# A fused vision-text layer on one core: another order of the same stages on every engine

## What was changed

The list ORDER is replaced by another one. It has the same stages with the same indices; the positions and shifts differ, and with them which image each stage works on in a step. All instructions of the stages and all their waits stay as they are. Both lists run over 69 steps (the lowest shift is -5 in both). The diff, cut to its beginning and end:

```diff
         ORDER = [
-            ("vq", -2, -1), ("outq", -3, 2), ("outcast", -3, 2), ("grow", -2, 0), ("quant", -2, 4),
-            ("project", -3, -1), ("prq", -3, -1), ("score", -2, 5), ("share", -2, 1), ("sum", -2, 2),
-            ("pick", -4, 1), ("alpha", -2, 2), ("vconv", -2, -1), ("residual", -3, -1), ("weigh", -2, 0),
-            ("stats2", -3, -1), ("below", -2, 3), ("embed", -1, -1), ("quot", -2, 3), ("mean2", -3, -1),
...
-            ("qzload", -1, 2), ("value", -2, 4), ("silu", -3, 2), ("square", -1, 2), ("mmU", -3, 3),
-            ("power", -1, 2), ("expo", -1, 1), ("copyp", -2, 5), ("score", -1, 4), ("value", -2, 5),
-            ("v", -1, -1), ("gate", -3, 2), ("silu", -3, 3), ("outcast", -2, 1), ("expo", -1, 2),
-            ("sum", -1, 1), ("low", -1, 0), ("alpha", -1, 1), ("mmG", -3, 3),
+            ("r_score", -4, -1), ("low", -3, 4), ("mmG", -5, 7), ("r_biased", -4, -1), ("weigh", -3, 3),
+            ("qkq", -2, 5), ("turnp", -3, 3), ("alpha", -3, 5), ("conv", -2, 2), ("r_pairs", -4, -1),
+            ("down", -5, 5), ("top", -2, 0), ("act", -5, 6), ("gate", -5, 7), ("grow", -3, 4),
...
+            ("power", -2, 1), ("quant", -2, 3), ("outq", -3, 2), ("qzload", -2, 2), ("v", -2, -1),
+            ("silu", -4, 0), ("vq", -2, -1), ("u", -2, 0), ("outcast", -3, 2), ("r_weight", -4, -1),
+            ("project", -3, -1), ("peak", -2, 2), ("square", -2, 0), ("top", -2, 3), ("prq", -3, -1),
+            ("vconv", -2, -1), ("below", -2, 2), ("mmU", -4, 1), ("silu", -4, 1), ("peak", -2, 3),
+            ("gate", -4, 0), ("residual", -3, -1), ("u", -2, 1), ("expo", -2, 0), ("quot", -2, 2),
+            ("square", -2, 1), ("stats2", -3, -1), ("mean2", -3, -1), ("expo", -2, 1), ("below", -2, 3),
+            ("embed", -1, -1), ("embed_h", -1, -1), ("score", -2, 4), ("mmG", -4, 1), ("sum", -2, 0),
...
+            ("copyp", -2, 2), ("pick", -4, 6), ("score", -1, 0), ("qzload", -1, 1), ("grow", -2, 3),
+            ("mmU", -4, 8), ("qk", -1, 5), ("quant", -1, 0),
         ]
```

More of the change, by code:

```diff
@@ L305, in fused_layer @@
         ORDER = [
-            ("vq", -2, -1), ("outq", -3, 2), ("outcast", -3, 2), ("grow", -2, 0), ("quant", -2, 4),
-            ("project", -3, -1), ("prq", -3, -1), ("score", -2, 5), ("share", -2, 1), ("sum", -2, 2),
-            ("pick", -4, 1), ("alpha", -2, 2), ("vconv", -2, -1), ("residual", -3, -1), ("weigh", -2, 0),
-            ("stats2", -3, -1), ("below", -2, 3), ("embed", -1, -1), ("quot", -2, 3), ("mean2", -3, -1),
-            ("top", -2, 4), ("u", -2, 3), ("txtload", -1, -1), ("quant", -2, 5), ("act", -4, 1),
@@ L311, in fused_layer @@
[L311 to L350, removed]
@@ L351, in fused_layer @@
-            ("mmG", -3, 2), ("copyw", -3, -1), ("peak", -1, 3), ("turnp", -2, 5), ("store", -5, -1),
-            ("qzload", -1, 2), ("value", -2, 4), ("silu", -3, 2), ("square", -1, 2), ("mmU", -3, 3),
-            ("power", -1, 2), ("expo", -1, 1), ("copyp", -2, 5), ("score", -1, 4), ("value", -2, 5),
-            ("v", -1, -1), ("gate", -3, 2), ("silu", -3, 3), ("outcast", -2, 1), ("expo", -1, 2),
-            ("sum", -1, 1), ("low", -1, 0), ("alpha", -1, 1), ("mmG", -3, 3),
+            ("r_score", -4, -1), ("low", -3, 4), ("mmG", -5, 7), ("r_biased", -4, -1), ("weigh", -3, 3),
@@ new lines, in fused_layer @@
+            ("qkq", -2, 5), ("turnp", -3, 3), ("alpha", -3, 5), ("conv", -2, 2), ("r_pairs", -4, -1),
+            ("down", -5, 5), ("top", -2, 0), ("act", -5, 6), ("gate", -5, 7), ("grow", -3, 4),
+            ("r_top_pairs", -4, -1), ("peak", -2, 0), ("score", -2, 1), ("share", -3, 5), ("silu", -5, 8),
+            ("copyp", -3, 3), ("value", -3, 2), ("pick", -5, 7), ("outcast", -3, 0), ("quant", -2, 1),
+            ("below", -2, 0), ("mmG", -5, 8), ("weigh", -3, 4), ("value", -3, 3), ("low", -3, 5),
@@ new lines, in fused_layer @@
+            ("act", -5, 7), ("grow", -3, 5), ("top", -2, 1), ("turnp", -3, 4), ("down", -5, 6),
+            ("r_take_pairs", -4, -1), ("gate", -5, 8), ("r_penalty", -4, -1), ("weigh", -3, 5), ("pick", -5, 8),
+            ("outq", -3, 1), ("r_masked", -4, -1), ("act", -5, 8), ("copyp", -3, 4), ("outcast", -3, 1),
+            ("score", -2, 2), ("down", -5, 7), ("value", -3, 4), ("quant", -2, 2), ("quot", -2, 0),
+            ("mmU", -4, 0), ("top", -2, 2), ("peak", -2, 1), ("r_top", -4, -1), ("below", -2, 1),
@@ new lines, in fused_layer @@
+            ("turnp", -3, 5), ("power", -2, 0), ("score", -2, 3), ("down", -5, 8), ("r_take", -4, -1),
+            ("quot", -2, 1), ("mmG", -4, 0), ("copyp", -3, 5), ("value", -3, 5), ("result", -5, -1),
+            ("power", -2, 1), ("quant", -2, 3), ("outq", -3, 2), ("qzload", -2, 2), ("v", -2, -1),
+            ("silu", -4, 0), ("vq", -2, -1), ("u", -2, 0), ("outcast", -3, 2), ("r_weight", -4, -1),
+            ("project", -3, -1), ("peak", -2, 2), ("square", -2, 0), ("top", -2, 3), ("prq", -3, -1),
@@ new lines, in fused_layer @@
+            ("vconv", -2, -1), ("below", -2, 2), ("mmU", -4, 1), ("silu", -4, 1), ("peak", -2, 3),
+            ("gate", -4, 0), ("residual", -3, -1), ("u", -2, 1), ("expo", -2, 0), ("quot", -2, 2),
+            ("square", -2, 1), ("stats2", -3, -1), ("mean2", -3, -1), ("expo", -2, 1), ("below", -2, 3),
+            ("embed", -1, -1), ("embed_h", -1, -1), ("score", -2, 4), ("mmG", -4, 1), ("sum", -2, 0),
+            ("down", -4, 0), ("r_part0", -4, -1), ("sum", -2, 1), ("r_rest", -4, -1), ("alpha", -2, 0),
@@ new lines, in fused_layer @@
+            ("alpha", -2, 1), ("r_part1", -4, -1), ("r_part2", -4, -1), ("quant", -2, 4), ("spread2", -3, -1),
+            ("norm2", -3, -1), ("share", -2, 0), ("score", -2, 5), ("chosen", -4, -1), ("txtload", -1, -1),
+            ("top", -2, 4), ("copyw", -4, -1), ("mmU", -4, 2), ("quant", -2, 5), ("split2", -3, -1),
+            ("silu", -4, 2), ("peak", -2, 4), ("share", -2, 1), ("gate", -4, 1), ("pick", -4, 1),
+            ("stats", -1, -1), ("mmG", -4, 2), ("u", -2, 2), ("power", -2, 2), ("mean", -1, -1),
@@ new lines, in fused_layer @@
+            ("spread", -1, -1), ("turn2", -3, 0), ("copy2", -3, 0), ("mmU", -4, 3), ("square", -2, 2),
+            ("store", -5, -1), ("act", -4, 1), ("turn2", -3, 1), ("quot", -2, 3), ("copy2", -3, 1),
+            ("pick", -4, 2), ("down", -4, 1), ("gate", -4, 2), ("silu", -4, 3), ("low", -2, 0),
+            ("norm", -1, -1), ("low", -2, 1), ("top", -2, 5), ("route", -3, -1), ("split", -1, -1),
+            ("act", -4, 2), ("logit", -3, -1), ("lmax", -3, -1), ("expo", -2, 2), ("u", -2, 3), ("turn", -1, 0),
@@ new lines, in fused_layer @@
+            ("power", -2, 3), ("mmG", -4, 3), ("below", -2, 4), ("copy", -1, 0), ("below_max", -3, -1),
+            ("peak", -2, 5), ("square", -2, 3), ("sum", -2, 2), ("quot", -2, 4), ("gate", -4, 3),
+            ("turn", -1, 1), ("alpha", -2, 2), ("grow", -2, 0), ("expo", -2, 3), ("copy", -1, 1),
+            ("weigh", -2, 0), ("mmU", -4, 4), ("qk", -1, 0), ("u", -2, 4), ("mmG", -4, 4), ("power", -2, 4),
+            ("pick", -4, 3), ("below", -2, 5), ("silu", -4, 4), ("gate", -4, 4), ("mmU", -4, 5),
@@ new lines, in fused_layer @@
+            ("grow", -2, 1), ("act", -4, 3), ("qkq", -1, 0), ("gates", -3, -1), ("qk", -1, 1), ("sum", -2, 3),
+            ("imgload", 0, -1), ("share", -2, 2), ("weigh", -2, 1), ("down", -4, 2), ("qk", -1, 2),
+            ("mmG", -4, 5), ("qkq", -1, 1), ("silu", -4, 5), ("alpha", -2, 3), ("qkq", -1, 2), ("qk", -1, 3),
+            ("r_ratio", -3, -1), ("mmU", -4, 6), ("qk", -1, 4), ("pick", -4, 4), ("quot", -2, 5),
+            ("square", -2, 4), ("u", -2, 5), ("turnp", -2, 0), ("qkq", -1, 3), ("low", -2, 2), ("expo", -2, 4),
@@ new lines, in fused_layer @@
+            ("gate", -4, 5), ("silu", -4, 6), ("mmU", -4, 7), ("qkq", -1, 4), ("share", -2, 3),
+            ("r_exp", -3, -1), ("down", -4, 3), ("copyp", -2, 0), ("silu", -4, 7), ("sum", -2, 4),
+            ("r_sum", -3, -1), ("act", -4, 4), ("square", -2, 5), ("r_inverse", -3, -1), ("grow", -2, 2),
+            ("alpha", -2, 4), ("low", -2, 3), ("turnp", -2, 1), ("pick", -4, 5), ("down", -4, 4),
+            ("conv", -1, 0), ("qzload", -1, 0), ("conv", -1, 1), ("power", -2, 5), ("weigh", -2, 2),
@@ L356, in fused_layer @@
+            ("expo", -2, 5), ("value", -2, 0), ("mmG", -4, 6), ("copyp", -2, 1), ("act", -4, 5), ("sum", -2, 5),
+            ("value", -2, 1), ("gate", -4, 6), ("share", -2, 4), ("outq", -2, 0), ("turnp", -2, 2),
+            ("copyp", -2, 2), ("pick", -4, 6), ("score", -1, 0), ("qzload", -1, 1), ("grow", -2, 3),
+            ("mmU", -4, 8), ("qk", -1, 5), ("quant", -1, 0),
         ]
```

## The program it belongs to

```python
h = concat(patchify(x) @ W.T + b + pos_emb, txt)        # 64 images, 121 + 128 tokens, D = 192
n = layernorm(h)
qkv = fq(n @ fq_weight(w_qkv).T + b_qkv)                # fake-quantized, 12 heads of 16
p = log_int_softmax(fq(q @ k.T / 4))                    # integer exponent, result a power of two
h = h + fq(fq(p @ v) @ fq_weight(w_proj).T + b_proj)
n = layernorm(h)
w = top-4-of-16 routing weights of softmax(n @ gate_w + gate_b), 4 of 8 groups kept
h = h + sum over e of w_e * ((silu(n @ Wu_e + bu_e) * (n @ Wg_e + bg_e)) @ Wd_e + bd_e)
      + the shared expert (as an expert with weight 1)
```

## Baseline

| what | value |
|---|---|
| time, median of 3 | 3656.51 us |
| the profiled execution's own time | 3656.18 us |
| its span | 3654.5 us |
| TensorE busy | 3400.6 us (93%) |
| VectorE busy | 3419.2 us (94%) |
| ScalarE busy | 3154.3 us (86%) |
| GpSimd busy | 871.2 us (24%) |
| mean granted TensorE clock | 0.991 |

### Profiler output for the unedited kernel

How to read it: one execution, slowest core, us unless ns; L and a number is a source line. 1 busy time by engine, 2 the same in 40 slices (tenths; PEclk the granted TensorE clock), 3 DMA queues, 4 the chain that set the end, 5 groups by cost and what they waited for, 6 DMA issues and landing times. The chain is left out here.

```text
span 3654.5 us, 98125 instructions
## 1 busy us (share of the span) xinstructions
PE 3400.6 (93%) x30764; PEld 2895.3 (79%) x30764; DVE 3419.2 (94%) x10283; ACT 3154.3 (86%) x6224; POOL 871.2 (24%) x1647
## 2 busy tenths in 40 slices
PE   0158999999999999999999999999999999999999
PEld 0137888888888888888888888888888888888888
DVE  0579999999999999999999999999999999999995
ACT  0079999999999999999999999999999999999992
POOL 2022222222222222222222222222222222222220
PEclk9978999999999999999999999999999999999999
DMA  4100001000100000010000001000100000000000
GB/s 86 34 20 20 22 18 26 25 18 22 26 25 16 25 24 21 20 25 25 18 23 25 25 16 25 25 19 21 26 25 16 24 24 25 16 25 25 20 15 8
DMA packets 158083, 85.77 MB, mean 23 GB/s; under 512 B 52411, under 2 KB 155330, under 8 KB 157570
## 3 DMA queue, kind: packets, MB, share of 16 engines
q1 hardware_dynamic: 157570, 79.50, 8.9%
HBM read 54.89 MB, written 12.24 MB: 18 GB/s over the span
## 5 line engine op out<-in xcount | busy, mean ns | idle before, releaser
L1138 PE MATMUL pU<-x2T,UG 128*128 128x250 f16 x8704 | 1226.9, 270 | 0.1
L1138 PEld LDWEIGHTS pU<-x2T,UG 128*128 128x128 f16 x8704 | 818.4, 97 | 118.1 <-DVE work L983 0.8
L1162 PE MATMUL pY<-WD,work 128*128 128x192 f32 (+1 forms) x4352 | 812.9, 329 | 0.1
L1162 PEld LDWEIGHTS pY<-WD,work 128*128 128x128 f32 (+1 forms) x4352 | 691.4, 188 | 8.2 <-DVE work L988 0.4
L922 DVE SCALAR_TENSOR_TENSOR work<-work,cst 128x249 f32<-128x249 f32 (+1 forms) x1536 | 669.2, 490 | 11.7 <-issue 7.0
L593 ACT ACTIVATE work<-work,alpha 128x249 f32<-128x249 f32 (+1 forms) x1536 | 645.9, 502 | 1.3 <-DVE alpha L934 1.1
L577 ACT ACTIVATE work<-a,room 128x249 bf16<-128x249 int8 (+1 forms) x1536 | 644.0, 501 | 0.2 <-POOL room L520 0.2
L1138 PE MATMUL pU<-x2T,UGB 67*128 67x250 f16 x2176 | 592.7, 272 | 0.0
L602 ACT ACTIVATE passing<-pX,cst 128x512 int16<-128x512 int16 (+3 forms) x768 | 476.6, 680 | 4.8 <-PE pX L1090 4.8
L902 DVE TENSOR_REDUCE rmax<-a 128x4 f32<-128x996 int8 (+1 forms) x384 | 452.0, 1177 | 25.7 <-ACT a L568 25.2
L943 DVE SCALAR_TENSOR_TENSOR work<-work 128x996 bf16<-128x996 bf16 (+1 forms) x384 | 453.5, 1181 | 0.2 <-issue 0.2
(11 more groups left out here) (206 smaller groups left out, 5488.8 us busy)
## 6 DMA issues: line engine op xcount, KB each, us to landing
img<-in_x_dram SPq DMA_DIRECT2D x896, 23.5 KB
img<-in_x_dram SPq DMA_DIRECT2D x768, 21.4 KB
qz<-qb SPq DMA_DIRECT2D x768, 15.6 KB, 1.8
h<-in_txt_dram SPq DMA_DIRECT2D x64, 96.0 KB, 1.9
out_dram<-yout SPq DMA_DIRECT2D x64, 96.0 KB
out_dram<-yout SPq DMA_DIRECT2D x64, 90.8 KB
WD<-in_L_ffn_Wd_dram SPq DMA_DIRECT2D x1, 1536.0 KB
work<-in_L_ffn_Wu_dram SPq DMA_DIRECT2D x2, 512.0 KB
```

What stands on the lines that cost most here:

```text
L1138: a = mm(pU[:, s, q * EVEN:(q + 1) * EVEN], weights, x2T[i % 2][0:w, m, 0:EVEN], start=m == 0, stop=m == BLOCKS - 1)
L1162: a = mm(pY[0:n, t * 256:t * 256 + D], (act_[k % 2] if k else up[0])[:, c:c + n], WD[:, e, :], start=k == 0 and t == 0, stop=e == E - 1, s ...
```

## Timing with the edit

Change in run time: -1.4%.

The kernel after takes 3603.42 us (median of 4 runs, 3602.18 to 3604.12) against 3656.05 us for the kernel before, measured beside it: a ratio of 0.9855, 95% interval [0.9844, 0.9867].

A forecast was written before the change was run, and what follows sets the result against it. The prediction took VectorE and TensorE as both full, leaving only idle time, dependent neighbours and the ends to win: 3656.5 - 20 (some 0.3 us a period over 64 images) + 6 (drain) = about 3643 us, range 3615 to 3670.

The forecast's parts named there:

- VectorE is idle only some 0.4 us of a period: Steady stretch: VectorE is busy 992.08 of 1000 us; a third of its idle 0.4 us a period might go.
- Dependent neighbours, 0.2 us a period: On VectorE, five pairs of dependent neighbours become three, at about 0.11 us each: 0.2 us a period less.
- A longer drain, 6 us: End of the run: the last image's FFN has less of its predecessor's behind it; 6 us more.
- The strongest way to be slower: TensorE waits for the one pX buffer, 0.4 us a period; with longer drain about 3685 us; slower: chance 0.23.
- The direction: Whole kernel: faster by over 0.2% at 0.53, within 0.2% at 0.24, slower by over 0.2% at 0.23.

## Looking back

### Why the gain was larger than forecast

**The cause.** The kernel before had two engines full at once, and each lost time of its own in every image, at a period of 52.9 us: TensorE's weight load stood 0.75 us at the first scores because the transfer of qz (the copy of q that they read) had not landed, and VectorE lost about a microsecond to collisions with GpSimd's casts and to dependent neighbours, that is, instructions that follow directly on the one whose result they need. The new list takes away the wait and most of the collisions, and the period is 52.2 us. Neither alone is worth much, which four kernels show:

| | TensorE waits for qz | it does not |
|---|---|---|
| old list | 3656 us | 3645.6 us (q and k projected in turns, so that the load starts earlier) |
| new list | 3647.9 us (first group's load put behind the second's) | 3603.4 us |

From the upper left corner, each against runs of the kernel before beside it, a step to the right is worth 10 us, a step down 7 us, both together 53 us. That is what two limits in turn look like: whichever is removed alone, the other holds the pace. In the new list VectorE has room (51.6 us of work in a period of 52.17), and a wait of 0.74 us per image, put back, costs 44.5 us over 64 images.

**What of VectorE's part was shown.** In the old list without the wait, cutting GpSimd's casts of q, k, v and the attention output to a sliver took off about 27 us, with VectorE's order untouched: its work fell from 52.5 to 51.9 us per image and its idle time did not fall. The same cut in the new list changed nothing (3602.0 against 3603.4 us), as VectorE does not set the pace there. Moving five dependent pairs apart in the old list without the wait took off 18 us (3645.6 to 3627.1). The two were not run together, so they can't be added, and the last 16 us between the kernel with cut casts and the kernel after were not taken apart. The pairs were still in that kernel, and one collision too: VectorE's bitwise AND over 996 int16 columns, six an image, took 695 ns on average there and 667 in the kernel after. One of the six took 0.81 us, beside two GpSimd operations that were not cut, and that is some 9 us over 64 images; whether they are paid was not tried.

**VectorE is idle only some 0.4 us of a period, and the change can win only that, the time between neighbours, and the ends.** This step of the forecast failed. It took a busy share of 99% as a floor. VectorE's work per image fell from 52.5 to 51.6 us with not one instruction less, because the busy time held stretches: an addition of 16 columns took 358 ns in the old list and 144 in the new one. The stretch beside GpSimd was 0.93 us per image and is 0.25, so it makes up some 0.7 us of the 0.9 that the work lost.

**Dependent neighbours, 0.2 us a period.** The forecast counted five such pairs on VectorE in the old list and three in the new one, at 0.11 us each. Right in kind and about the right size per pair: in the old list without the wait, taking five apart gave 18 us, 18 / 64 = 0.28 us per image, net of a new collision (a sum of four columns, 0.47 us in place of 0.16); with that 0.31 us added back it is 0.12 us a pair. With the wait still there the same edit made the kernel 5.6 us slower. The term could not be had by itself, and the prediction had no term for what held it back. Its count also missed a sixth pair of the old list, the stages power and expo of unit 4.

**The wait for qz was left out of the sum.** This is the missing term. The page before showed it: 35.6 us of TensorE's idle time ahead of the scores, put down to that transfer. It was the only wait of the matmuls in the list from 600 to 3400 us, and the longest of the weight loads that waited for a result: 39.8 us over 53 images. The prediction went to VectorE's account and never priced it. 64 x 0.75 us is 48 us, close to the 44.5 us that it costs where VectorE has room.

**A longer drain, 6 us.** The drain is longer by about 2 us only, and the fill, which had no term, is shorter: the first image ends 7 us earlier (350.6 against 357.6 us).

**The strongest way to be slower: TensorE waits for pX, the one PSUM bank that v and the projection share, and the time is 3685 us.** It did not come. (Its own terms, 64 x 0.4 and 6 us, add up to 3688, and either figure lies above the stated range.) The new list does hold a wait there, but on VectorE, which has room: 15.8 us over 50 images in the steady stretch of the kernel after.

```profile
DVE v L897 <- PE pX L1062: 15.8, 50, 0.3
```

The direction was forecast rightly, but the sum held the smaller part: 13 of the 53 us, from pairs, idle time and the drain. Neither the wait for qz nor the collisions with GpSimd was in it.

### What to carry to other kernels

Where two engines are both some 99% busy, price each one's losses apart and expect them to count only together: an experiment that removes one of them and shows little has not refuted it. Busy time is not work: compare the mean length of one instruction with the shortest of its kind, and look at what GpSimd does beside the long ones. A wait that occurs once per iteration, on an engine that is otherwise full, belongs in the sum first, at its length times the number of iterations, as the most that it can give: here 48 us, of which 10 came while VectorE was full as well.

### What the runs showed of the hardware

Several kinds of VectorE instructions that start while GpSimd casts are lengthened, and the lengthening is counted as busy. Not all are: the AND over 996 int16 columns took 0.67 us beside the cast of q as well as alone. Short ones end when the cast ends, within 0.04 us: 0.36 us for an addition of 16 columns (0.14 to 0.17 without a cast), 0.47 us for a sum of four columns beside the 1.19 us cast of v (0.16 without). A scalar_tensor_tensor of 249 columns took 0.59 to 0.62 us beside the casts of q and k, 0.47 alone:

```profile
1027.84 0.47 DVE L922 SCALAR_TENSOR_TENSOR work<-work,cst 121x249 f32<-121x249 f32 x1
...
1028.20 0.40 POOL L501 TENSOR_SCALAR qb<-qk 128x249 bf16<-128x249 int8 x1 [2.09 <-ACT qk L613]
...
1028.24 0.62 DVE L922 SCALAR_TENSOR_TENSOR work<-work,cst 121x249 f32<-121x249 f32 x1
...
1028.56 0.56 POOL L501 TENSOR_SCALAR kb<-qk 128x249 bf16<-128x249 int8 x1
...
1028.79 0.59 DVE L922 SCALAR_TENSOR_TENSOR work<-work,cst 121x249 f32<-121x249 f32 x1
```

The instruction that had begun before the cast kept its 0.47 us. The first cast ends at 1028.60 us and the instruction that began in it at 1028.86; the second cast at 1029.12 and the instruction at 1029.38. So each ends 0.26 us after its cast, and the same holds for all 106 that began within a cast of q or k in the kernel before, 600 to 3400 us (0.258 to 0.263 us). That reads as a full wait for the cast, of which the first 0.21 us of the instruction's own 0.47 are hidden.

The Trainium skill, page "SBUF — State Buffer", section "Who interferes with whom", says that "only the shared port pair causes contention, and it's an exclusive lock"; its section "SBUF: two separate sides" counts VectorE instructions with two SBUF inputs among those that take it, against a GpSimd operation that reads SBUF. By that rule the trace agrees for the two short additions (0.33 and 0.36 us, each ending with the cast) and for the scalar_tensor_tensor, which ends a constant 0.26 us after it. The sum of four columns has a single tensor input, so this clause does not cover it, and these rows leave open why it waited.
